# Four weight buffers instead of two, and one load for each head's weights, in an attention and FFN layer on eight cores

**Trace summary.** The page is one execution under the profiler, slowest core; times in us unless marked ns, Lnnn a source line. Parts: engine busy times, 40 slices in busy tenths (PEclk is TensorE's granted clock), DMA queues, the critical chain, the costliest instruction groups (busy, mean ns, idle before and its releaser), DMA issues.

```text
span 10474.9 us, 86471 instructions; the slowest of 8 cores (10392.7 to 10474.9 us)
## 1 busy us (share of the span) xinstructions
PE 6570.1 (63%) x31754; PEld 3230.9 (31%) x31754; DVE 2374.5 (23%) x4178; ACT 1236.3 (12%) x2077; POOL 189.7 (2%) x170
## 2 busy tenths in 40 slices
PE   3400016766666576777766777766777767677767
PEld 3300012222222222333332334322334322333332
DVE  2346650010100101222221222221222220222221
ACT  2223320000100000111100111100111100111100
POOL 2200000000000000000000000000000000000000
PEclk6555559989899898888888888888888888888888
DMA  8945543323233233322212322212322212322212
GB/s 234 244 142 176 176 142 87 87 79 89 75 87 83 83 83 84 73 65 67 64 59 93 73 65 65 64 59 95 73 65 65 62 60 87 80 67 65 59 62 79
DMA packets 1273848, 945.73 MB, mean 90 GB/s; under 512 B 828251, under 2 KB 1222235, under 8 KB 1242715
## 3 DMA queue, kind: packets, MB, share of 16 engines
q1 hardware_dynamic: 1248188, 839.52, 29.2%
q0 software_dynamic: 25248, 100.68, 3.6%
HBM read 839.38 MB, written 100.67 MB: 90 GB/s over the span
## 4 chain that ended last, share of the span: by engine, by line
PE 44%; DMA 31%; DVE 12%; issue 5%; ACT 4%; DVEq 2%; SPq 0%; POOL 0%; ACTq 0%; POOLq 0%
PE pb L182 15%; PE pb L184 14%; PE pb L183 13%; DMA wsv<-sc_wv 13%; DMA wsk<-sc_wk 4%; DMA wst<-sc_wf 3%; DMA wst<-sc_wo 3%; DVE x_t L361 3%; DMA wbuf<-nw 1%; ACT wbuf L348 1%; PE pb L488 1%; DMA wbuf<-pw 1%; DMA sc_wv<-lnf_hi 1%; DVE mv L454 1%; DMA sc_wq<-lnf_hi 1%
## 5 line engine op out<-in xcount | busy, mean ns | idle before, releaser
L182 PE MATMUL pb<-wsv,lnf_hi 128*128 128x512 bf16 x2048 | 809.4, 395 | 927.0 <-DMA wsv<-sc_wv 832.2
L182 PE MATMUL pb<-lnf_hi,wsk 128*128 128x512 bf16 x2048 | 797.0, 389 | 172.1 <-DMA wsk<-sc_wk 158.4
L183 PE MATMUL pb<-wsv,lnf_hi 128*128 128x512 bf16 x2048 | 810.6, 396 | 0.0
L184 PE MATMUL pb<-wsv,lnf_lo 128*128 128x512 bf16 x2048 | 808.6, 395 | 0.0
L183 PE MATMUL pb<-lnf_lo,wsk 128*128 128x512 bf16 x2048 | 796.5, 389 | 0.0
L184 PE MATMUL pb<-lnf_hi,wsk 128*128 128x512 bf16 x2048 | 796.1, 389 | 0.0
L182 PEld LDWEIGHTS pb<-wsv,lnf_hi 128*128 128x128 bf16 x2048 | 203.5, 99 | 1506.1 <-issue 1387.2
L196 DVE SCALAR_TENSOR_TENSOR v_lo<-pb,v_hi 128x512 bf16<-128x512 f32 x128 | 82.5, 686 | 2391.5 <-ACT v_hi L190 2391.5
L488 PE MATMUL pb<-id128f_s,wbuf 128*128 128x128 f32 x768 | 191.0, 424 | 644.9 <-DVEq L476 584.1
L269 PE MATMUL pb<-id128f_s,x_t 128*128 128x128 f32 x256 | 58.0, 420 | 854.5 <-DVEq L365 854.5
L182 PE MATMUL pb<-wst,o_hi 128*128 128x512 bf16 x1024 | 394.2, 385 | 121.0 <-DMA wst<-sc_wo 84.0
(11 more groups left out here) (177 smaller groups left out, 9388.6 us busy)
## 6 DMA issues: line engine op xcount, KB each, us to landing
wsv<-sc_wv SPq DMA_DIRECT2D x1024, 256.0 KB, 3.0
wsk<-sc_wk SPq DMA_DIRECT2D x256, 512.0 KB, 6.0
wbuf<-pw SPq DMA_DIRECT2D x64, 1024.0 KB, 5.2
wbuf<-nw SPq DMA_DIRECT2D x64, 1024.0 KB, 4.7
wsq<-sc_wq SPq DMA_DIRECT2D x128, 512.0 KB, 6.2
wst<-sc_wo SPq DMA_DIRECT2D x256, 256.0 KB, 2.9
wst<-sc_wf SPq DMA_DIRECT2D x256, 256.0 KB, 2.9
wbuf<-wq SPq DMA_DIRECT2D x16, 1024.0 KB, 9.2
```

The costliest lines, as they stand in the source:

```text
L182: T.matmul(out, lT_hi, r_hi, start=start, stop=False, tile_position=tp)
L183: T.matmul(out, lT_hi, r_lo, start=False, stop=False, tile_position=tp)
L184: return T.matmul(out, lT_lo, r_hi, start=False, stop=stop, tile_position=tp)
```

**Timings so far.**

| what | value |
|---|---|
| time, median of 2 runs | 10,911.96 us |
| the profiled execution's own time | 10,476.5 us |
| its span (slowest core) | 10,474.9 us |
| TensorE matmul busy | 6,570.1 us (63%) |
| VectorE, ScalarE, GpSimd busy | 2,374.5, 1,236.3, 189.7 us |
| chain that ended last, by engine | PE 44%, DMA 31%, DVE 12% |
| of it, DMA into `wsv`, `wsk`, `wst` from `sc_wo` | 13%, 4%, 3% |
| loads of `wsv` | 1,024 of 256 KB, median 3.0 us from issue to landing |
| loads of `wsk` | 256 of 512 KB, median 6.0 us |
| loads of `wst` from `sc_wo` | 256 of 256 KB, median 2.9 us |

**Reference program.**

```python
def layer(x):                                   # x: [4, 4096, 2048] float32
    x = x + layernorm(attn(layernorm(x)))
    x = x + layernorm(ffn(layernorm(x)))
    return x

def attn(x):                                    # 16 heads of 128, chunks of 64
    q, k, v = proj(wq), proj(wk), proj(wv)      # x @ w.T, split into heads
    q = (q @ fq1_w.T + fq1_b) * (q @ fq2_w.T + fq2_b)
    k = (k @ fk1_w.T + fk1_b) * (k @ fk2_w.T + fk2_b)
    kv = exclusive_cumsum_over_chunks(kc.T @ vc)
    o = (qc * scale) @ kv + tril((qc * scale) @ kc.T) @ vc
    o = o * rsqrt(mean(o * o) + EPS) * norm_w   # per head
    return o @ wo.T

def ffn(x):
    soft = sigmoid(pweight) - sigmoid(nweight)  # [2048, 2048, 4]
    weight = einsum('oin,n->oi', soft, exps * sigmoid(mask_weight)) * scale
    return x @ weight.T + quantised_bias
```

**Change tried.**

`wsv` and `wst` get four buffers and four semaphores instead of two. The V projection and the output projection use all four; the FFN still uses two of the four `wst` buffers (`% 2` stays there). The scratch for Q and K weights goes from `[H, D, 2, DK]` to `[H, 32, 128, DK]`, so that the two parts of a block are separate 128-row slabs, and the weights of a head are stored and loaded in one transfer instead of two. To make room, small scratch tiles become slices of `x_t` and `wbuf`, the causal mask becomes bf16, and two unused constants and their loads go.

```diff
-    sc_wq = nc.dram_tensor("sc_wq", [H, D, 2, DK], BF16, kind="Internal").ap()
+    sc_wq = nc.dram_tensor("sc_wq", [H, NIC * 2, 128, DK], BF16,
+                           kind="Internal").ap()
...
-        wsv = sbuf("wsv", [128, 2 * 2 * 512], BF16)
-        wst = sbuf("wst", [128, 2 * 2 * 512], BF16)
+        wsv = sbuf("wsv", [128, 4 * 2 * 512], BF16)
+        wst = sbuf("wst", [128, 4 * 2 * 512], BF16)
...
-        on_f32 = sbuf("on_f32", [128, 512])
-        trimask = sbuf("trimask_s", [128, 128])
+        trimask = sbuf("trimask_s", [128, 128], BF16)
+        fmstage = x_t[:, 0:128]
+        on_f32 = wbuf[:, 2560:3072]
+        b16r = x_t[:, 128:192]
...
-            load_ser(id64f[:], id64f_d)
-            load_ser(id128b[:], id128b_d)
...
                 if which in ("q", "k"):
-                    dst = dsc[oc].rearrange("(ic p) hl o -> p ic hl o", p=128)
+                    dst = dsc[oc].rearrange("g p o -> p g o")
+                    ev_w = store(dst, stg.rearrange("p (g o) -> p g o", g=2 * NIC),
+                                 s_stg[buf], ev=ev_lo_all)
                 else:
...
-                store(dst[:, :, 0, :], stg4[:, :, 0, :], s_stg[buf],
-                      ev=ev_lo_all)
-                ev_w = store(dst[:, :, 1, :], stg4[:, :, 1, :], s_stg[buf])
+                    store(dst[:, :, 0, :], stg4[:, :, 0, :], s_stg[buf],
+                          ev=ev_lo_all)
+                    ev_w = store(dst[:, :, 1, :], stg4[:, :, 1, :], s_stg[buf])
...
                 def wv_load(ic, gate):
-                    buf = ic % 2
+                    buf = ic % 4
...
-                wv_ev[0] = wv_load(0, st8["wsv_gate"][0])
-                wv_ev[1] = wv_load(1, st8["wsv_gate"][1])
+                for jj in range(4):
+                    wv_ev[jj] = wv_load(jj, st8["wsv_gate"][jj])
...
                         if half == 0:
-                            if ic + 2 < NIC:
-                                wv_ev[ic + 2] = wv_load(ic + 2, ev_ic)
-                            else:
-                                wv_ev[(ic + 2) % NIC] = wv_load((ic + 2) % NIC,
-                                                                ev_ic)
-                        elif ic + 2 < NIC:
-                            wv_ev[ic + 2] = wv_load(ic + 2, ev_ic)
-                        if half == 1 and ic >= NIC - 2:
+                            wv_ev[(ic + 4) % NIC] = wv_load((ic + 4) % NIC,
+                                                            ev_ic)
+                        elif ic + 4 < NIC:
+                            wv_ev[ic + 4] = wv_load(ic + 4, ev_ic)
+                        if half == 1 and ic >= NIC - 4:
                             st8["wsv_gate"][buf] = ev_ic
...
-                ev_wk = load(wsk.rearrange("p (ic hl o) -> p ic hl o",
-                                           ic=NIC, hl=2)[:, :, 0, :],
-                             sc_wk[h].rearrange("(ic p) hl o -> p ic hl o",
-                                                p=128)[:, :, 0, :],
+                ev_wk = load(wsk.rearrange("p (g o) -> p g o", g=2 * NIC),
+                             sc_wk[h].rearrange("g p o -> p g o"),
                              s_wk, ev=st8["stage_k_free"])
-                ev_wk = load(wsk.rearrange("p (ic hl o) -> p ic hl o",
-                                           ic=NIC, hl=2)[:, :, 1, :],
-                             sc_wk[h].rearrange("(ic p) hl o -> p ic hl o",
-                                                p=128)[:, :, 1, :], s_wk)
...
                     for h in range(H):
-                        buf = (fb * H + h) % 2
+                        buf = (fb * H + h) % 4
```

More of the change, by code:

```diff
@@ L54, in build @@
     out_d = nc.dram_tensor("out", [2048, D], F32, kind="ExternalOutput").ap()
-    sc_wq = nc.dram_tensor("sc_wq", [H, D, 2, DK], BF16, kind="Internal").ap()
-    sc_wk = nc.dram_tensor("sc_wk", [H, D, 2, DK], BF16, kind="Internal").ap()
+    sc_wq = nc.dram_tensor("sc_wq", [H, NIC * 2, 128, DK], BF16,
+                           kind="Internal").ap()
+    sc_wk = nc.dram_tensor("sc_wk", [H, NIC * 2, 128, DK], BF16,
+                           kind="Internal").ap()
     sc_wv = nc.dram_tensor("sc_wv", [NIC, 128, 2, D], BF16, kind="Internal").ap()
@@ L63, in build @@
     id128f_d = nc.inline_tensor(np.eye(128, dtype=np.float32), name="id128f").ap()
[L64 to L68, removed]
+    trimask_d = nc.inline_tensor(np.triu(np.ones((128, 128))).astype(
+        ml_dtypes.bfloat16), name="trimask").ap()
     taps = {}
@@ L112, in build @@
         gn_s = sbuf("gn_s", [128, 4]); gn_r = sbuf("gn_r", [128, 4])
-        consts = sbuf("consts", [128, 8])
         cc = sbuf("cc", [128, 4]); ncc = sbuf("ncc", [128, 4])
@@ L117, in build @@
         id128f = sbuf("id128f_s", [128, 128])
-        id64f = sbuf("id64f_s", [64, 64])
-        id128b = sbuf("id128b_s", [128, 128], BF16)
-        trimask = sbuf("trimask_s", [128, 128])
+        trimask = sbuf("trimask_s", [128, 128], BF16)
         ones_bf = sbuf("ones_bf", [1, 128], BF16)
-        ones_f = sbuf("ones_f", [1, 128])
         row4 = sbuf("row4", [1, 4]); row4b = sbuf("row4b", [1, 4])
         bs11 = sbuf("bs11", [1, 1]); fs11 = sbuf("fs11", [1, 1])
-        b16 = sbuf("b16", [128, 16]); b16b = sbuf("b16b", [128, 16])
-        b16r = sbuf("b16r", [128, 64]); b16br = sbuf("b16br", [128, 64])
         b16hi = sbuf("b16hi", [128, 16], BF16); b16lo = sbuf("b16lo", [128, 16], BF16)
-        sgn = sbuf("sgn", [128, 16])
-        sgn2 = sbuf("sgn2", [128, 16])
-        fmstage = sbuf("fmstage", [128, 128])
+        fmstage = x_t[:, 0:128]
+        on_f32 = wbuf[:, 2560:3072]
+        b16r = x_t[:, 128:192]
+        b16 = x_t[:, 256:272]; b16b = x_t[:, 272:288]
+        sgn = x_t[:, 288:304]; sgn2 = x_t[:, 304:320]
+        ones_f = x_t[0:1, 320:448]
+        b16br = x_t[:, 192:256]
         pb = [stack.enter_context(nc.psum_tensor(f"pb{i}", [128, 512], F32))
@@ L146, in build @@
         s_wq = Sem("s_wq"); s_wk = Sem("s_wk")
-        s_wv = [Sem("s_wv0"), Sem("s_wv1")]
-        s_wt = [Sem("s_wt0"), Sem("s_wt1")]
+        s_wv = [Sem("s_wv0"), Sem("s_wv1"), Sem("s_wv2"), Sem("s_wv3")]
+        s_wt = [Sem("s_wt0"), Sem("s_wt1"), Sem("s_wt2"), Sem("s_wt3")]
         s_stg = [Sem("s_stg0"), Sem("s_stg1")]
@@ L151, in build @@
         s_ld2 = Sem("s_ld2")
-        dma_sems = [s_misc, s_ld, s_x, s_wq, s_wk, s_wv[0], s_wv[1],
-                    s_wt[0], s_wt[1], s_stg[0], s_stg[1], s_out, s_tap, s_ld2]
+        dma_sems = ([s_misc, s_ld, s_x, s_wq, s_wk, s_out, s_tap, s_ld2,
+                     s_stg[0], s_stg[1]] + s_wv + s_wt)
         sT = Sem("sT"); sV = Sem("sV"); sS = Sem("sS")
@@ L443, in _ @@
                 "x_free": None, "wbuf_free": ev_bload, "lnf_free": None,
-                "v_free": None, "wsv_gate": [None, None], "wst_gate": [None, None],
+                "v_free": None, "wsv_gate": [None] * 4, "wst_gate": [None] * 4,
                 "stage_q_free": None, "stage_k_free": None,
@@ L586, in emit_proj @@
                 bk, bq = bankpair(h)
-                ev_wk = load(wsk.rearrange("p (ic hl o) -> p ic hl o",
-                                           ic=NIC, hl=2)[:, :, 0, :],
-                             sc_wk[h].rearrange("(ic p) hl o -> p ic hl o",
-                                                p=128)[:, :, 0, :],
+                ev_wk = load(wsk.rearrange("p (g o) -> p g o", g=2 * NIC),
+                             sc_wk[h].rearrange("g p o -> p g o"),
                              s_wk, ev=st8["stage_k_free"])
-                ev_wk = load(wsk.rearrange("p (ic hl o) -> p ic hl o",
-                                           ic=NIC, hl=2)[:, :, 1, :],
-                             sc_wk[h].rearrange("(ic p) hl o -> p ic hl o",
-                                                p=128)[:, :, 1, :], s_wk)
                 if phase2:
[L597 to L600, removed]
+                    ev_wq = load(wsq.rearrange("p (g o) -> p g o", g=2 * NIC),
+                                 sc_wq[h].rearrange("g p o -> p g o"),
                                  s_wq, ev=st8["stage_q_free"])
[L602 to L605, removed]
                 ev_kp = proj_mms(wsk, bk, ev_wk, ev_lnf)
@@ L666, in emit_fmap @@
                         wait(V, ev_qsp)
-                        V.tensor_tensor(wbuf[:, 2560:3072], qp_hi[:], qp_lo[:],
+                        V.tensor_tensor(wbuf[:, 3072:3584], qp_hi[:], qp_lo[:],
                                         OP.add)
                         ev = sV.inc(V.drain())
-                        store(taps["q0"], wbuf[:, 2560:3072], s_tap, ev=ev)
+                        store(taps["q0"], wbuf[:, 3072:3584], s_tap, ev=ev)
                     if tap and h == 0 and "kp0" in taps:
@@ L673, in emit_fmap @@
                         wait(V, s_tap.now())
-                        V.tensor_tensor(wbuf[:, 2560:3072], kp_hi[:], kp_lo[:],
+                        V.tensor_tensor(wbuf[:, 3072:3584], kp_hi[:], kp_lo[:],
```

(6 more changed lines are left out.)

**Forecast.** The prediction took TensorE, waiting for weights, to bound the kernel. 750 us from V projections, 75 us from the output projection and 0 from merged loads summed to 825 us off the timed 10,912 us: about 10,080 us, range 9,610 to 10,250 us.

**Outcome.** New time over old: 0.9077, so faster.

| what | before | after |
|---|---|---|
| median time | 10,807.8 us (10 runs, 10,460.7 to 10,948.4) | 9,674.5 us (11 runs, 9,460.7 to 10,045.2) |
| ratio of the times, disturbed runs left out | 1 | 0.9077, 95% interval 0.901 to 0.9144 |
| span of the profiled execution | 10,474.9 us | 9,457.9 us |
| median core of each die in it | 10,425.3 and 10,436.8 us | 9,434.9 and 9,412.5 us |
| TensorE matmul busy | 6,570.1 us (63%) | 6,395.3 us (68%) |

The kernel became 9.2% faster.

A forecast was written before the change was run, and what follows sets the result against it.

The forecast's parts named there:

- a load's round trip: V projection: with two buffers, two groups take one round trip of about 3.4 us plus one group of 1.29 us.
- about 200 GB/s: V projection with four buffers: loads need 256 KB per 1.29 us, which should fit the DMA engines with a little queueing.
- The feared case: V projections: eight cores' loads stretch landings with depth, groups stay at about 2.3 us, and the kernel takes about 10,860 us.
- 750 us for the V projections: V projections: four buffers take away 90% of TensorE's 832.2 us wait for `wsv`, 750 us.
- The granted clock is already 0.98 there: V and output projections: the granted clock is already 0.98, so little gain comes from it.
- The output projection's 75 us: Output projection: four buffers take away 75 of the 84.0 us wait for `wst` from `sc_wo`.
- The merged K and Q loads were counted as 0: K and Q weight loads: merged 1 MB loads move the same 256-byte pieces, so 0, give or take 50 us.
- The few microseconds for dropped start-up loads: Start-up: scratch tiles laid over `x_t` and `wbuf` drop two loads, saving a few microseconds.

**Why the prediction was right.**

**The main cause: four V buffers cover a load's round trip that two could not.** The prediction said that a 256 KB load comes back about 3.4 us after its buffer falls free (the round trip), that the six matmuls which one load feeds (a group) need only 1.29 us, and that with two buffers every two groups take one round trip and one group, 4.69 us. That is what the runs show. TensorE's wait for V weights fell from 832.2 to 61.6 us. With the V ring alone put back to two buffers the wait was 869.4 us and the dies' median cores took 10,394 and 10,414 us, against 9,435 and 9,413 us with the whole change and 10,425 and 10,437 us before it. With the four V buffers alone (and the small tiles moved to make room for them) they took 9,445 and 9,459 us. Nor did the merged K and Q loads do it by halving the packets: with K and Q alone back at two loads a head (1,273,624 packets against 680,216) the wait for V weights was 30.9 us. With three buffers, (3.4 + 1.29) / 3 = 1.56 us for each group, 0.27 us too long, should cost 277 us over 1,024 groups; the wait was 217.2 us, and one die's median core took 9,669 us, 234 to 257 us more than with four.

**The loads had room in the DMA engines.** The prediction asked for about 200 GB/s, having seen 107 GB/s at 35% of the engines' time. After the change, a stretch of the V projection without a stop moved 182 GB/s at 57%, and the median time from issue to landing grew from 3.0 to 3.5 us. The feared case, landings that stretch in step with the number in flight, did not come. The Trainium skill ("DMA: Bandwidth & Descriptors", section "Anatomy of one DMA — SWDGE (gpsimd) path") says of DMAs issued from GpSimd that each carries a fixed cost of roughly 2 us, mostly the wait until its last byte is confirmed to have landed. The loads here are issued by SyncE, and the trace agrees in kind: no V load landed in under 2.8 us, yet two more in flight added only 0.5 us to the median. Depth hid that time here: 61.6 us of the wait are left.

**The term that was mis-sized: 750 us for the V projections measured 931 us.** The step was to take 90% of the wait for V weights and nothing else. The wait gave 771 us. The rest came because idle time is not the whole price of a stop (a matmul that begins over 60 ns after the one before it has ended). Matmuls in a run start 0.215 us apart but each lasts 0.38 us, so they overlap; after a stop the next one begins 0.38 us plus the idle time after the last one's start, so a stop costs its idle time and 0.163 us more. The trace before shows it in the starts, 1.70 us apart with 1.31 us of idle time:

```profile
1591.44 0.38 PE L184 MATMUL pb<-wsv,lnf_lo 128*128 128x512 bf16 x1
1593.14 0.38 PE L182 MATMUL pb<-wsv,lnf_hi 128*128 128x512 bf16 x1 [1.31 <-DMA wsv<-sc_wv]
```

Stops in V projections fell from 852 to 148, and 704 × 0.163 = 115 us. The Trainium skill ("TensorE: Matmul & The Clock Gate", section "Single matmul latency") gives (398 + N)/2.4 ns for a single matmul at the high clock level, an estimate of 379 ns for 512 columns. The trace agrees: the median V matmul after lasts 379 ns (the profile models the ends of matmuls; the starts are recorded).

**"The granted clock is already 0.98 there, so little comes from it" was read from one projection.** Over all 32, 427 of 6,144 V matmuls ran at half speed (they lasted over 0.5 us) before, 221 after. Such a stretch after the change, by its starts and by its window (granted clock third from the end):

```profile
1580.57 0.63 PE L178 MATMUL pb<-wsv,lnf_hi 128*128 128x512 bf16 x1
1581.00 0.63 PE L179 MATMUL pb<-wsv,lnf_hi 128*128 128x512 bf16 x1
```

```profile
1579.72:1582.28 2.56, 2.56 (x8) 0.91 (x7) 0.00 (x0) 0.00 (x0) 0.00 (x0) 0.50 0.35 83
```

At 0.50, the 1.2 GHz level, starts lie 0.43 us apart instead of 0.215. 206 fewer such matmuls are worth 206 × 0.21 = 43 us. 115 + 43 = 158 us; added up over the V projections, the time between successive starts less the idle time fell by 156.5 us. Before the clock fell, TensorE had stopped for 2.32 us for VectorE's split between the two passes and had resumed at 1577.99 us; why it fell there is not settled.

**The output projection's 75 us measured 112 us** for the same reasons: 84 us of wait, 130 fewer stops, 18 fewer matmuls at half speed (84 + 21 + 4 = 109).

**The merged K and Q loads were counted as 0, give or take 50 us; they cost 52 to 74 us.** With K and Q alone put back to two loads each, one die's median core took 9,361 us against 9,413 and 9,435 us with the whole change. K heads took 1,530.0 us there (working 1,373.7, idle 156.3, one core) and 1,584.1 us with the merged loads (1,397.3 and 186.8). The forecast counted bytes and pieces as unchanged. The pieces changed, from 256 to 1,024 bytes, and still a head's 1 MB landed later, at a median of 7.1 us after its issue in the first four tiles, against 6.7 us from the first of two issues to the second's landing. TensorE's wait for K weights was 174.4 us with the merged loads and 156.0 us without, 18 of the 31 us of idle time. The 24 us of working time go with the clock: 338 K matmuls ran at half speed with the merged loads, 228 without, and 110 × 0.21 = 23 us. On every core compared, the three kernels with merged loads (the whole change, and it with two and with three V buffers) have 293 to 407 such K matmuls, the three with two loads a head (before, K and Q alone put back, the four V buffers alone) 201 to 279. Why the merged form lands later, and why the clock falls more often with it, was not tried. The Trainium skill ("DMA: Bandwidth & Descriptors", section "Measured (HBM→SBUF, 128 partitions, SWDGE, issued from GpSimd)") advises batches of 1 MiB and more for a high share of the peak rate; here, where TensorE waits for the landing, two of 512 KB were better.

The few microseconds for dropped start-up loads can't be read: the first V matmul came 5.7 us earlier, and other runs of kernels with the same preparation differ by more (1,519.3 us with two V buffers, 1,552.6 us with four).

The forecast of 10,080 us, 7.6% below the time it started from, was cautious rather than wrong: the change brought 9.2%. From the profiled 10,475 us it gave 9,650 us, 825 us off, where 9,458 us and 1,017 us off were measured. That the median of 9,674.5 us lies inside the range of 9,610 to 10,250 us is in part luck: 5 of the 11 runs took less than 9,610 us.

**What to carry to other kernels.**

Where an engine waits for loads through a ring, take the distance between two starts that use the same buffer: it is one round trip plus one buffer's work, and the depth needed is that distance divided by the work. Here 4.69 / 1.29 = 3.6: two buffers left 832 us of wait, three 217, four 62. Check that the DMA engines have room for the higher rate (57% of their time here). Count the stops as well as their idle time, since after each the next matmul no longer overlaps the one before it. Then try the depth alone: a second edit in the same change, here the merged loads, can hide a loss behind the gain.

**What the runs showed of the hardware that was not expected.**

Putting a head's two loads into one changed the packets, not only their number: in the traces 786,432 packets of 256 B (in the kernel with K and Q alone put back to two loads) became 196,608 of 1,024 B, of the same bytes. The page after, whole kernel on the slowest core:

```profile
DMA packets 680216, 945.63 MB, mean 100 GB/s; under 512 B 38139, under 2 KB 628603, under 8 KB 649083
```

The loads of `wsk` (count, size, median us to landing), after, and then with K and Q alone put back to two loads:

```profile
wsk<-sc_wk SPq DMA_DIRECT2D x128, 0.2 KB, 7.0
```

```profile
wsk<-sc_wk SPq DMA_DIRECT2D x256, 512.0 KB, 6.0
```

(The size of the merged form is shown as 0.2 KB; it moves the same 1 MB a head.) Four times larger packets brought no earlier landing: 7.0 us for the one load, 6.0 us for each of the two, and both within 6.7 to 6.9 us of the first issue, since the two overlap. Why the merged form lands later was not tried.
